# Local-attention layers: per-token LayerNorm scale, half-array mask matmuls, and a moved value projection

**Profile.** How to read it: one execution, slowest core, us unless ns; L and a number is a source line. 1 busy time by engine, 2 the same in 40 slices (tenths; PEclk the granted TensorE clock), 3 DMA queues, 4 the chain that set the end, 5 groups by cost and what they waited for, 6 DMA issues and landing times. The chain is left out here.

```text
span 4728.0 us, 193017 instructions
## 1 busy us (share of the span) xinstructions
PE 4220.1 (89%) x74452; PEld 3406.3 (72%) x74465; DVE 3795.1 (80%) x6502; ACT 3363.7 (71%) x5951; POOL 2753.7 (58%) x3197
## 2 busy tenths in 40 slices
PE   7889976697366899999999999999999999999997
PEld 4444433376254788878887888888887888888886
DVE  5777755644336899989999999989999999999995
ACT  4555521255134789979988899888998889888995
POOL 3222213634324677767776777767776777677772
PEclk8989878799677999999999999999999999999998
DMA  3000004252221211121111111121112111121111
GB/s 154 1 0 0 0 0 121 90 189 84 88 76 45 54 44 42 49 59 50 43 45 55 52 49 43 43 67 43 48 43 61 48 46 45 44 66 44 49 42 38
DMA packets 141887, 255.23 MB, mean 54 GB/s; under 512 B 34160, under 2 KB 56944, under 8 KB 137072
## 3 DMA queue, kind: packets, MB, share of 16 engines
q1 hardware_dynamic: 133520, 235.49, 17.0%
q0 software_dynamic: 8192, 17.84, 1.2%
HBM read 70.76 MB, written 44.04 MB: 24 GB/s over the span
## 5 line engine op out<-in xcount | busy, mean ns | idle before, releaser
L2566 POOL TENSOR_TENSOR d_rc<-d_rc,d_rs 128x512 f32<-128x512 f32 x768 | 964.0, 1277 | 463.0 <-DVE d_rs L2649 447.6
L2576 POOL TENSOR_TENSOR d_rc<-d_rc,d_inv 128x1024 f32<-128x1024 f32 x384 | 722.9, 1903 | 128.2 <-DVE d_inv L2670 127.9
L2132 PE MATMUL d_pair<-d_W_high,d_xs_high 128*128 128x512 f32 x1152 | 519.1, 451 | 117.4 <-issue 34.4
L2649 DVE TENSOR_TENSOR d_rc<-d_pair,d_rot 128x512 f32<-128x512 f32 x768 | 527.5, 687 | 93.7 <-ACT d_sq L2381 75.7
L2381 ACT ACTIVATE d_sq<-d_pair 128x512 f32<-128x512 f32 x768 | 435.2, 596 | 138.9 <-PE d_pair L2132 133.8
L2649 DVE TENSOR_TENSOR d_rs<-d_pair,d_rot 128x512 f32<-128x512 f32 x768 | 522.1, 680 | 0.0
L2132 PE MATMUL d_pair<-d_W_high,d_xs_low 128*128 128x512 f32 x1152 | 461.4, 401 | 0.0
L2132 PE MATMUL d_pair<-d_W_low,d_xs_high 128*128 128x512 f32 x1152 | 460.7, 400 | 0.4 <-issue 0.4
L2659 DVE TENSOR_REDUCE d_ss<-d_sq 128x16 f32<-128x1024 f32 x384 | 448.2, 1208 | 0.0
L2279 PE MATMUL d_pair<-d_OT,d_Wo 128*128 128x128 f32 x3072 | 380.7, 278 | 0.0
L2176 PE MATMUL d_pair<-d_ident,d_rc 128*128 128x128 f32 x3072 | 367.5, 273 | 1.0 <-ACT d_sq L2381 1.0
(11 more groups left out here) (378 smaller groups left out, 11104.5 us busy)
## 6 DMA issues: line engine op xcount, KB each, us to landing
d_VW<-d_V SPq DMA_DIRECT2D x768, 128.0 KB
d_VW<-d_V SPq DMA_DIRECT2D x576, 64.0 KB
leaf_rows<-a_zeros SPq DMA_DIRECT2D x12, 1152.0 KB, 14.6
q_xrow<-leaf_rows SPq DMA_DIRECT2D x24, 576.0 KB
leaf_out<-q_yrow SPq DMA_DIRECT2D x24, 512.0 KB
d_W_whole<-Wqkv_dram SPq DMA_DIRECT2D x7, 1536.0 KB, 6.4
f_xrow<-leaf_rows SPq DMA_DIRECT2D x8, 576.0 KB, 3.6
b_table<-q_w_dram SPq DMA_DIRECT2D x4, 1024.0 KB, 8.0
```

The lines of the kernel that those rows point to most:

```text
L2132: mm = nc.tensor.matmul(target, x_part[:, t.par, :], w_part[:, c, :], start=n == 0, stop=n == 2)
L2566: nc.gpsimd.tensor_tensor(own[:, :, a, :], own[:, :, a, :], other[:, :, 1 - a, :], ALU.add).then_inc(s[f"add{qk}_ready"], 1)
L2576: nc.gpsimd.tensor_tensor(heads(rc[:, t.par, half, :]), heads(rc[:, t.par, half, :]), inv[:, t.par, half, :].unsqueeze(2).to_broadcast([12 ...
L2649: ins = nc.vector.tensor_tensor(heads(target), heads(ps[:, j, :]), rot[:, t.par, half, cs, :].unsqueeze(1).to_broadcast([128, HP, DH]), AL ...
```

**Timings so far.**

| | before |
|---|---|
| time, median of 3 (range) | 4724.15 us (4722.18 to 4735.0) |
| the profiled execution, its time / its span | 4729.9 / 4728.0 us |
| busy over the span: PE, DVE, ACT, POOL | 89%, 80%, 71%, 58% |
| 3500 to 4000 us, inside the layers: PE, DVE, ACT, POOL busy | 481.2, 463.9, 435.8, 361.1 of 500 us |
| granted TensorE clock in 3500 to 4000 us | 0.99 |
| start of `rotated` q1 on DVE in three slots that follow each other | 3493.73, 3509.40, 3525.53 us |

**Computes.**

```python
def local_attention(q, k, v):            # windows of 32 queries, 64 keys each
    ...
    sim = jnp.einsum('bhwie,bhwje->bhwij', bq, bk2) * QK_SCALE
    sim = jnp.where(mask, -jnp.finfo(sim.dtype).max, sim)
    attn = jax.nn.softmax(sim, -1)
    out = jnp.einsum('bhwij,bhwje->bhwie', attn, bv2)
    return out.reshape(b, h, n, d)
...
def ffn_layer(x, g, bln, W1, b1, W2, b2):
    mu = x.mean(-1, keepdims=True)
    var = ((x - mu) ** 2).mean(-1, keepdims=True)
    xn = (x - mu) / jnp.sqrt(var + 1e-05) * g + bln
    hg = xn @ W1 + b1
    a, gate = jnp.split(hg, 2, -1)
    return a * jax.nn.gelu(gate, approximate=False) @ W2 + b2
for i in range(DEPTH):                   # DEPTH = 6
    x = attn_layer(shift_tokens(x), Wqkv[i], q_scale[i], k_scale[i], Wo[i]) + x
    x = ffn_layer(shift_tokens(x), ln_g[i], ln_b[i], W1[i], b1[i], W2[i], b2[i]) + x
```

**Patch.** The variance moves from a matmul to an accumulated sum of ScalarE's square, with tokens on partitions. The standard deviation and its reciprocal are then one number per token instead of a 128x128 tile, and the normalised tile is turned back by one transpose on TensorE. VectorE makes the norm between rotating q0 and k0 instead of at the slot's start, and ScalarE takes its two parts of it earlier in its slot. The mask matmuls contract over 64 rows instead of 128, one in each half of the array. `values(tile(0), 0)` runs ahead of the gate and the scores instead of behind the scores. `xn` gets a second buffer.

```diff
-                wait(pe, "std_ready", t, -4)                       # queries_turned
...
-                    nc.tensor.matmul(s_pair[:, odd, :], ident_b[:], mask[:, t.par, :].unsqueeze(1).to_broadcast([128, HP, DH]),
+                    half = slice(64 * odd, 64 * odd + 64)
+                    nc.tensor.matmul(s_pair[:, odd, :], mask_rows[half, t.par, :], mask[half, :].unsqueeze(1).to_broadcast([64, HP, DH]),
                                      start=True, stop=False, skip_group_check=True)
...
-                nc.tensor.matmul(centred_bank[:, 0:128], centre[:], xs2[:], start=True, stop=True).then_inc(s["mean_done"], 1)
-            def variance(t):
...
-                nc.tensor.matmul(var_bank[:, 0:128], mean_w[:], xsq[:], start=True, stop=True).then_inc(s["var_done"], 1)
+                nc.tensor.matmul(centred_bank[:, 0:128], xs2[:], centre[:], start=True, stop=True).then_inc(s["mean_done"], 1)
+            def normalised_turned(t):
...
+                wait(pe, "xh_ready", t)
+                nc.tensor.transpose(centred_bank[:, 128:256], xh[:], ident[:]).then_inc(s["xht_done"], 1)
...
                 values(tile(1), 1)
-                variance(tile(5))
                 project(tile(4))
+                normalised_turned(tile(5))
                 queries_turned(tile(1))
                 keys_turned(tile(1))
                 hidden_up(tile(6))
                 attention_turned(tile(3))
                 probabilities_turned(tile(2))
+                values(tile(0), 0)
                 hidden_gate(tile(5))
                 scores(tile(1))
-                values(tile(0), 0)
                 attend(tile(2))
...
-                nc.scalar.activation(xsq[:], centred_bank[:, 0:128], ACT.Square).then_inc(s["xsq_ready"], 1)
+                nc.scalar.activation(xsq[:], centred_bank[:, 0:128], ACT.Square, accum_out=xsq_sum[:]).then_inc(s["xsq_ready"], 1)
...
-                nc.scalar.activation(std[:], var_bank[:, 0:128], ACT.Sqrt, bias=eps[:, 0:1]).then_inc(s["std_ready"], 1)
+                nc.scalar.activation(std[:], xsq_sum[:], ACT.Sqrt, bias=eps[:, 0:1], scale=1.0 / 128).then_inc(s["std_ready"], 1)
...
-                nc.scalar.activation(xn[:], xh[:], ACT.Identity, bias=vecs_n[:, 1:2], scale=vecs_n[:, 0:1]).then_inc(s["xn_ready"], 1)
+                nc.scalar.activation(xn[:, t.par, :], centred_bank[:, 128:256], ACT.Identity, bias=vecs_n[:, 1:2], scale=vecs_n[:, 0:1]).then_inc(s["xn_ready"], 1)
...
                 load_sqrt(tile(6))
+                deviation(tile(6))
                 squares(tile(1), 1, "k", 1)
-                deviation(tile(6))
                 take_values(tile(2), 1)
                 squares(tile(1), 0, "q", 0)
                 squares(tile(1), 1, "k", 0)
+                normalised(tile(6))
                 take_queries_turned(tile(2))
                 take_keys_turned(tile(2))
-                normalised(tile(6))
...
-                nc.vector.tensor_tensor(xh[:], centred_bank[:, 0:128], rstd[:], ALU.mult).then_inc(s["xh_ready"], 1)
+                nc.vector.tensor_scalar(xh[:], centred_bank[:, 0:128], rstd[:, 0:1], None, ALU.mult).then_inc(s["xh_ready"], 1)
...
-                layernorm(tile(6))
                 add_attention(tile(5))
...
                 rotated(tile(0), 0, "q", 0)
+                layernorm(tile(5))
                 rotated(tile(0), 1, "k", 0)
```

More of the change, by code:

```diff
@@ L1888, in local_attention_layers @@
         rot = sb("d_rot", [128, 2, 2, 2, DH])
-        mask = sb("d_mask", [128, 2, DH], BF16)
-        ident_b = sb("d_ident_b", [128, 128], BF16)
+        mask = sb("d_mask", [128, DH], BF16)
+        mask_rows = sb("d_mask_rows", [128, 2, 128], BF16)
         ident = sb("d_ident", [128, 128])
         centre = sb("d_centre", [128, 128])
-        mean_w = sb("d_mean_w", [128, 128])
         eps = sb("d_eps", [128, 1])
@@ L1921, in local_attention_layers @@
         xsq = sb("d_xsq", [128, 128])
-        std = sb("d_std", [128, 128])
-        rstd = sb("d_rstd", [128, 128])
+        xsq_sum = sb("d_xsq_sum", [128, 1])
+        std = sb("d_std", [128, 1])
+        rstd = sb("d_rstd", [128, 1])
         xh = sb("d_xh", [128, 128])
-        xn = sb("d_xn", [128, 128])
+        xn = sb("d_xn", [128, 2, 128])
         G = sb("d_G", [128, HCH, 128])
@@ L1930, in local_attention_layers @@
         proj_bank, down_bank, centred_bank = pair[1][:, 0, :], pair[1][:, 0, :], pair[1][:, 1, :]
-        var_bank, gate_bank, up_bank = pair[0][:, 1, :], pair[2][:, 1, :], pair[3][:, 0, :]
+        gate_bank, up_bank = pair[2][:, 1, :], pair[3][:, 0, :]
         names = """w_in wo_in w1a_in w1g_in w2_in vecs_n_in vecs_g_in vecs_a_in qks_in consts_in memset_done tables
@@ L1938, in local_attention_layers @@
             v0_ready v1_ready vw_in0 vw_in1 pv_done on_ready ot_done ot_ready proj_done xm_ready xs2_ready
-            mean_done xsq_ready var_done std_ready rstd_ready xh_ready xn_ready upa_done upg_done g_ready h_ready down_done x_ready
+            mean_done xsq_ready std_ready rstd_ready xh_ready xht_done xn_ready upa_done upg_done g_ready h_ready down_done x_ready
             sqrt_loaded gelu_loaded exp_loaded gate_pe gate_pool gate_sp""".split()
@@ L2039, in _ @@
             sp.dma_start(mask[:], dram["window_mask"]).then_inc(s["consts_in"], 16)
-            sp.dma_start(ident_b[:], dram["ident_b"]).then_inc(s["consts_in"], 16)
+            sp.dma_start(mask_rows[:], dram["window_rows"]).then_inc(s["consts_in"], 16)
             sp.dma_start(centre[:], dram["centre"]).then_inc(s["consts_in"], 16)
@@ L2122, in _ @@
             pe.wait_ge(s["consts_in"], 80)
-            pe.wait_ge(s["memset_done"], 6)
+            pe.wait_ge(s["memset_done"], 5)
             def product(t, target, what):
@@ L2261, in attention_turned @@
                 wait(pe, "xm_ready", t, -1)
-                wait(pe, "xh_ready", t, -2)
+                wait(pe, "xn_ready", t, -2)
                 if t.edge:
@@ L2290, in centred, with hidden @@
                     wait(pe, "xh_ready", t, -1)
-                nc.tensor.matmul(centred_bank[:, 0:128], centre[:], xs2[:], start=True, stop=True).then_inc(s["mean_done"], 1)
-            def variance(t):
+                nc.tensor.matmul(centred_bank[:, 0:128], xs2[:], centre[:], start=True, stop=True).then_inc(s["mean_done"], 1)
+            def normalised_turned(t):
                 if not t.live:
                     return
[L2296 to L2299, removed]
-                nc.tensor.matmul(var_bank[:, 0:128], mean_w[:], xsq[:], start=True, stop=True).then_inc(s["var_done"], 1)
-            def hidden(W1, ps, done):
+                wait(pe, "xh_ready", t)
+                nc.tensor.transpose(centred_bank[:, 128:256], xh[:], ident[:]).then_inc(s["xht_done"], 1)
+            def hidden(t, W1, ps, done):
                 for c in range(HCH):
-                    mm = nc.tensor.matmul(ps[0:HROWS[c], 128 * c:128 * c + 128], W1[:, 128 * c:128 * c + HROWS[c]], xn[:],
+                    mm = nc.tensor.matmul(ps[0:HROWS[c], 128 * c:128 * c + 128], W1[:, 128 * c:128 * c + HROWS[c]], xn[:, t.par, :],
                                           start=True, stop=True)
@@ L2316, in hidden_up @@
                     wait(pe, "h_ready", t, -1, HCH)
-                hidden(W1a, up_bank, "upa_done")
+                hidden(t, W1a, up_bank, "upa_done")
             def hidden_gate(t):
@@ L2327, in hidden_gate @@
                     wait(pe, "g_ready", t, -1, HCH)
-                hidden(W1g, gate_bank, "upg_done")
+                hidden(t, W1g, gate_bank, "upg_done")
             def down(t):
@@ L2369, in _ @@
         def _(act):
-            act.wait_ge(s["memset_done"], 6)
+            act.wait_ge(s["memset_done"], 5)
             def squares(t, half, qk, j):
@@ L2449, in squares_centred @@
                 wait(act, "mean_done", t)
-                wait(act, "var_done", t, -1)
-                nc.scalar.activation(xsq[:], centred_bank[:, 0:128], ACT.Square).then_inc(s["xsq_ready"], 1)
+                wait(act, "std_ready", t, -1)
+                nc.scalar.activation(xsq[:], centred_bank[:, 0:128], ACT.Square, accum_out=xsq_sum[:]).then_inc(s["xsq_ready"], 1)
             def load_sqrt(t):
@@ L2460, in deviation @@
                     return
-                wait(act, "var_done", t)
+                wait(act, "xsq_ready", t)
                 wait(act, "rstd_ready", t, -1)
-                nc.scalar.activation(std[:], var_bank[:, 0:128], ACT.Sqrt, bias=eps[:, 0:1]).then_inc(s["std_ready"], 1)
+                nc.scalar.activation(std[:], xsq_sum[:], ACT.Sqrt, bias=eps[:, 0:1], scale=1.0 / 128).then_inc(s["std_ready"], 1)
             def normalised(t):
@@ L2469, in normalised @@
                     act.wait_ge(s["vecs_n_in"], 16 * t.l + 16)
-                wait(act, "xh_ready", t)
-                wait(act, "upa_done", t, -1)
-                wait(act, "upg_done", t, -1)
```

(25 more changed lines are left out.)

**Effect.** Faster: a run takes 0.71% less time than it did.

| | before | after |
|---|---|---|
| time, median (range) | 4724.05 us (4722.18 to 4735.0) | 4690.49 us (4685.96 to 4700.78) |
| ratio to before, 95% interval | | 0.9929 [0.9912, 0.9945] |
| span of the profiled execution | 4728.0 us | 4698.5 us |
| 3500 to 4000 us: PE, DVE, ACT, POOL busy | 481.2, 463.9, 435.8, 361.1 | 476.9, 445.3, 436.6, 365.6 |
| q1 projection to the next one, two slots that follow each other | 15.67, 16.08 us | 15.23, 15.86 us |

The kernel is 34 us faster, where 82 us were forecast. The granted clock is 0.99 in both stretches. First TensorE after the change, from its timeline (start us, us from first start to last end); the difference of two starts is what a piece costs. The first and the second line start the slots of 15.23 and 15.86 us; the slot of 15.86 ends at the third line, with the jump of the loop, which covers two slots.

What follows compares the result with a forecast made beforehand. TensorE was taken to set the pace in the layers: savings of 0.11, 0.2 and 0.2 sum to 0.5 us a slot, taken as 0.43 for VectorE's ring; times 192 is 82, so 4724 - 82 = 4642 us, 8 in 10 within 4585 to 4705.

Steps and rivals of the forecast that it cites:

- TensorE is the bound, VectorE's shorter norm alone gives nothing: In the layers TensorE sets the pace; VectorE losing most of a 0.94 us reciprocal gains nothing, as it waits for scores.
- The variance for a transpose: On TensorE, one transpose estimated at 0.11 us replaces the variance's 0.22 us up to the projection: 0.11 saved a slot.
- The value projection moved: On TensorE, 0.90 us between scores and attention becomes about 0.7 among whole-array matmuls: 0.2 us saved a slot.
- The mask in two halves: On TensorE, two mask matmuls taking 0.52 us up to the scores run side by side in separate halves: about 0.2 saved.
- The ring through VectorE: From score maxima over rotating q1 to the next v1 projection: about 15.5 us, as long as TensorE's slot of 15.4.
- times 192: Over the whole run, the 0.43 us gained a slot was multiplied by 192, giving 82 us.

**Why the prediction was right in its direction and wrong in its size.**

The main cause of the measured 34 us: TensorE sets the pace in the layers, and the change takes 0.44 us of TensorE's work out of a slot, of which waits for VectorE give back 0.22 in every second slot. That makes 0.33 to 0.35 us a slot where 0.43 was forecast, in the 142 regular slots (those of the length that the steady loop has) and not in 192, some 49 us; the other slots lost 25 us where they were forecast to gain too, above all by a load that a layer's first norm now waits 3 to 5 us for. The measured 4690.49 us lies in the range that was given, 4585 to 4705, near its slow end.

**TensorE is the bound, VectorE's shorter norm alone gives nothing: right.** The change cut VectorE's reciprocal from 942 to 153 ns, and VectorE's wait before the score maxima grew from 0.5 to 1.4 us a slot (part of that is the later scores: with the value projection put back it was 0.7). With the norm left as it was and only the mask and the value projection changed, the regular slots were 0.1 us longer, which is TensorE's own variance matmul (0.22 us) against the transpose (0.11).

**The terms of TensorE's sum.** The variance for a transpose: 0.11 forecast, 0.11 found. The value projection moved: 0.2 forecast, 0.20 found in a slot that nothing holds, 0.12 of it in the projection (0.90 to 0.78 us) and 0.08, which the prediction did not name, in the transposes ahead of it. The mask in two halves: 0.2 forecast, 0.11 found. The two matmuls do run side by side (0.52 to 0.32 us up to the scores), but the array now changes its division ahead of the mask, from the whole to two halves of 64 rows, and the gate's matmuls up to there take 0.75 instead of 0.66. With the whole-array mask put back alone the kernel took 4704.75 us, ratio 0.9964 against 0.9929. The sum was thus 0.42 by parts, 0.44 from slot to slot (15.67 to 15.23), not 0.5.

**The ring through VectorE: right, and about as long as forecast.** The prediction said that the later scores make a ring from the score maxima over VectorE to the next v1 projection that is about as long as TensorE's slot, and took 0.43 a slot for it: 15.5 us for the ring, 15.4 for TensorE. The slots are 15.55 us in the mean, and would be 15.44 with TensorE's own work and the jump alone (15.23 and half of 0.41). So the ring binds, in every second slot: the regular slots went from 15.67 and 16.08 to 15.23 and 15.86, 0.33 to 0.35 in the mean. With the value projection put back behind the scores the waits went and the slots without them got 0.2 longer, 4694.7 us in all, so the move is worth about 8 us and not the 38 of 0.2 us times 192. With VectorE making the inverse lengths in its idle time ahead of the score maxima, and nothing else changed, TensorE's waits went, the slots were 15.21 and 15.59 and the kernel took 4669.54 us (0.9885 [0.9867, 0.9902]).

**The step that failed: times 192.** The prediction multiplied the gain of a regular slot by all 192 tiles. By the starts of the score maxima 142 of the 191 intervals are regular; they gave 142 times 0.35, 49 us. The other 49, in which the pipeline fills, a layer turns over or the norm's vectors arrive, and the draining at the end (2 us) gave nothing and cost 25 us between them in the profiled executions. Against the 82 us of the forecast this is 12 us less in the regular slots, 21 us that the others were counted to gain, and these 25:

- The five slots in which a layer's first tile is normalised got 17 us longer (19.8 each before; 21.8 to 24.7 after). ScalarE's normalisation moved ahead of the turned queries and keys in its slot, while the load of the LayerNorm vectors still stood behind the previous tile's up projection; the waits for it went from 7.6 to 19.5 us, and everything behind in ScalarE's order waited too. The prediction weighed the new order inside a slot only and names no load of a layer. With the load issued earlier and nothing else changed the kernel took 4676.26 us (0.9895 [0.9873, 0.9916]).
- The 35 slots around the turn of a layer (five times seven) came out 1 us shorter in sum, where 0.35 each would be 12. The slot of 28 us among them kept its length; TensorE waits there for VectorE to split the new layer's weights, 24.9 us in the five layer turns before the change and 30.4 after.
- The first nine slots got 7 us longer, in straight-line code ahead of the loop. With the mask, the move or the norm undone they stay as long (161 us against 154 before the change), so taking back any one part does not mend them. The granted clock over them is 0.92, a mean over its two levels, where it was 0.97 before the change (0.90 to 0.92 with a part undone), and TensorE stands idle 26.0 us where it stood 20.5, most of it ahead of attention matmuls, where the profile names nothing that is waited for. With the value projection put back the idle time is 21.5 us and the clock 0.90, and the slots are as long. The reason is open.

The first score maxima also come 5.5 us earlier than in the profile before the change (1516.6 and 1522.1 us). This arises ahead of the layers: their first instruction starts at 1480.2 and 1486.3 us, nothing ahead of it was changed, and over the seven profiles its start lies between 1473.2 and 1486.3, so it is taken as no part of the change. 49 us less 25, and these 5.5, make the 29.5 us between the two spans; the median times lie 34 us apart.

**What to carry to other kernels.**

Count what a slot gains only for the slots that are regular: list the starts of one instruction of the loop, see how many intervals are the common ones, and look at the once-a-layer loads of every operand whose reader moves earlier. Where the engine that sets the pace is made faster and sits in a ring with another engine, look for work of that other engine between its two waits that can go into its idle time; here two instructions of 0.5 us together, moved, paid 21 us. A smaller matmul in another division of the array pays only what the change of division leaves of it: here 0.11 of 0.2 us.

**What the runs showed of the hardware.**

- Two 64-row mask matmuls in the two halves of the array take 0.32 us up to the next matmul, where two of 128 rows take 0.52; entering this division from the whole array took 0.1 us, and the weight load of the first mask was not taken ahead of the mask there, as it was in the whole array (0.10 us ahead).
- A reciprocal on VectorE took 942 ns for 128x128, 353 for 128x32 and 153 for 128x1. ScalarE's accumulated sum comes as a second instruction, of 0.20 us, behind the square of 0.28 us.
- The jump of TensorE's loop shows as some 0.4 us more between the attention matmuls and the next q1 projection in every second slot, before and after the change; the profile names no one that is waited for there.
